# Tokens sorted by expert in one masked-expert layer of a fused decoder kernel

**Profiler page.** One profiled execution on the slowest core, in us unless ns is written; L12 is line 12 of the kernel. 1 busy time (PEld: TensorE's weight loads), 2 busy tenths in 40 slices (PEclk: granted clock), 3 DMA queues, 4 the chain that ended last, 5 costly groups with the idle time before them and its releaser, 6 DMA issues. The chain is left out here.

```text
span 1916.8 us, 32156 instructions
## 1 busy us (share of the span) xinstructions
PE 1604.5 (84%) x11677; PEld 1182.8 (62%) x11677; DVE 1411.8 (74%) x2370; ACT 802.5 (42%) x1261; POOL 528.5 (28%) x594
## 2 busy tenths in 40 slices
PE   7899999999898986465858779899995998898864
PEld 5678888888784663122536445687773885645631
DVE  3299999999565855899487764556684995657697
ACT  3367666766232545333234312433342002425544
POOL 2234443433242511577112103200000330414200
PEclk9899999999898988688979989999997999998985
DMA  3000000000000000000100020000001220010000
GB/s 149 28 29 27 25 25 27 20 26 14 12 1 13 2 8 36 0 0 0 47 3 2 28 110 4 12 18 12 12 19 55 73 70 28 4 59 2 1 1 23
DMA packets 18145, 49.24 MB, mean 26 GB/s; under 512 B 2035, under 2 KB 8436, under 8 KB 16886
## 3 DMA queue, kind: packets, MB, share of 16 engines
q1 hardware_dynamic: 18038, 47.78, 7.3%
HBM read 46.73 MB, written 1.05 MB: 25 GB/s over the span
## 5 line engine op out<-in xcount | busy, mean ns | idle before, releaser
L2183 DVE SCALAR_TENSOR_TENSOR arena<-psum,arena 128x1016 f32<-128x1016 f32 (+2 forms) x240 | 303.4, 1265 | 35.9 <-ACT arena L2120 30.2
L902 DVE TENSOR_REDUCE limits<-psum 128x4 f32<-128x512 f32 (+2 forms) x256 | 147.9, 619 | 81.7 <-PE psum L757 49.2
L2029 PE MATMUL psum<-ssm_XT_hi,ssm_split 128*128 128x512 f32 x640 | 194.6, 407 | 11.7 <-POOL ssm_split L1988 5.7
L870 ACT ACTIVATE PT<-psum 128x1024 f32<-128x1024 f32 x112 | 108.6, 1021 | 115.0 <-PE psum L788 115.0
L2029 PEld LDWEIGHTS psum<-ssm_XT_hi,ssm_split 128*128 128x128 f32 x640 | 116.3, 192 | 37.0 <-POOL ssm_split L1988 10.9
L2120 ACT ACTIVATE arena<-psum,arena 128x1024 f32<-128x1024 f32 x80 | 89.1, 1114 | 106.0 <-PE psum L2029 104.7
L2606 PE MATMUL psum<-expert,x 128*128 128x256 f16 x1024 | 114.0, 276 | 16.7 <-POOL expert L2592 16.7
L757 PE MATMUL psum<-K,QR 32*128 32x256 f32 (+1 forms) x320 | 118.4, 443 | 7.8 <-DVE limits L902 6.4
L2783 POOL TENSOR_TENSOR fed<-dtx,b_all 128x1024 f32<-128x1024 f32 x32 | 103.2, 3243 | 65.1 <-DVE state L2852 33.4
L2606 PEld LDWEIGHTS psum<-expert,x 128*128 128x128 f16 x1024 | 101.1, 99 | 29.5 <-issue 16.8
L2619 DVE SCALAR_TENSOR_TENSOR acc<-psum,gate_now,acc 128x256 f32<-128x256 f32 x256 | 111.9, 483 | 7.7 <-PE psum L2606 7.6
(11 more groups left out here) (446 smaller groups left out, 3857.8 us busy)
## 6 DMA issues: line engine op xcount, KB each, us to landing
expert_mask<-in_expert_masks SPq DMA_DIRECT2D x32, 256.0 KB, 2.6
arena<-in_ssm_in SPq DMA_DIRECT2D x16, 384.0 KB, 3.0
arena<-in_L_xattn SPq DMA_DIRECT2D x1, 5120.0 KB, 15.8
arena<-in_ssm_in SPq DMA_DIRECT2D x16, 256.0 KB, 3.0
arena<-in_L_ffn SPq DMA_DIRECT2D x1, 2592.0 KB, 8.9
arena<-in_L_xattn SPq DMA_DIRECT2D x2, 1280.0 KB, 9.6
arena<-in_L_ffn SPq DMA_DIRECT2D x1, 2176.0 KB, 8.4
ssm_gated<-in_ssm_z SPq DMA_DIRECT2D x4, 512.0 KB, 5.8
```

The source lines that it names most:

```text
L870: nc.scalar.activation(PT[:, u % 2, 2 * k:2 * k + 2, :, :].rearrange("p r h q -> p (r h q)"), p.psum[:, (2 + 2 * k) * 512:(4 + 2 * k) * 51 ...
L902: ins = nc.vector.tensor_reduce(limits[:, u % 2, r, :, k], score_bank(r)[:, :].rearrange("p (h k) -> p h k", h=4)[:, :, lo:hi], AX.X, ALU. ...
L2029: ins = nc.tensor.matmul(bank[tile_bank(r, tile) + half][:, :], w_part(tile, kw, c), x_part(kx, c, slice(half * 512, (half + 1) * 512)), s ...
L2183: ins = nc.vector.scalar_tensor_tensor(out[:, :, ago:], product[:, :, :P - ago], tap, out[:, :, ago:], ALU.mult, ALU.add)
```

**Timings so far.**

| | before |
|---|---|
| median of 3 runs | 1918.61 us (1918.14 to 1919.21) |
| the profiled execution's own time | 1918.69 us |
| its span in the trace | 1916.8 us |
| mean granted TensorE clock | 0.921 |
| busy: PE, DVE, ACT, POOL | 84%, 74%, 42%, 28% |

**Task.**

```python
def _L2_ffn_ref(x, weight, scale, expert_masks, router_w):
    logits = jnp.einsum('bsd,ed->bse', x, router_w)
    probs = jax.nn.softmax(logits, axis=-1)
    top1_w = jnp.max(probs, axis=-1)
    top1_idx = jnp.argmax(probs, axis=-1)
    w_q = jnp.clip(jnp.round(weight / THRESH), -1.0, 1.0)
    w_scaled = w_q * scale[:, None]
    def body(out, inputs):
        e_idx, mask_e = inputs
        y = jnp.einsum('bsi,oi->bso', x, w_scaled * mask_e)
        sel = (top1_idx == e_idx)[..., None]
        out = jnp.where(sel, y * top1_w[..., None], out)
        return (out, None)
    out, _ = jax.lax.scan(body, out0, (jnp.arange(E), expert_masks))
    return out
...
    x = _layernorm(x + _L2_ffn_ref(x, L2_ffn_weight, L2_ffn_scale, L2_ffn_expert_masks, L2_ffn_router_w), axis=-1)
```

**Change tried.** The sublayer becomes one block ahead of the epilogue. After the router, two matmuls with constant matrices count the tokens of each expert; VectorE works out each token's place in an order sorted by expert, and makes a 0/1 permutation matrix (8 tiles of 128 x 1024, fp16). Sixty-four matmuls bring x, in two fp16 parts, into that order and transposed. In sorted order each of the 8 tiles meets only a run of experts, so 39 (= 32 + 8 - 1) pairs of expert and tile suffice. Which they are depends on the data: VectorE writes a list of offsets, and PE and DVE each read two entries per step into registers, with which the operands are addressed. Each product is added to the sum of its tile times a 0/1 column that tells which slots belong to the expert. The masks are multiplied in by VectorE, two experts ahead of the router's softmax, six after the list, and 24 within the steps; all 32 stay in SBUF. ScalarE makes the transposed permutation (Abs, then Relu, of the distance between place and slot), and 128 matmuls bring the sum, again in two fp16 parts, back to the order of the tokens. The gate, the scale and the residual are applied tile by tile. Loops are unrolled. The layer's packed weights grow by 1,032 columns.

```diff
     if name == "L2_ffn":
-        return [("router", rows(i[pre + "router_w"].T)), ("weight", rows(i[pre + "weight"].T)), ("scale", everywhere(i[pre + "scale"]))]
+        return [("router", rows(i[pre + "router_w"].T)), ("weight", rows(i[pre + "weight"].T)), ("scale", everywhere(i[pre + "scale"])),
+                ("positions", everywhere(np.arange(T, dtype=np.float32))), ("slots", np.arange(T, dtype=np.float32).reshape(B, P).T)]
...
 def masked_experts(p):
...
+    E, RING = 32, 4
+    STEPS = E + B - 1
     mask_loaded = (s.mask_loaded0, s.mask_loaded1, s.mask_loaded2, s.mask_loaded3)
+    with ExitStack() as ctx, nc.Block(no_gpsimd_drain=True) as block:
         sb = lambda name, shape, dt=F32: ctx.enter_context(nc.sbuf_tensor(name, shape, dt))
+        x16 = sb("x16", [P, 2, B, D], F16)
+        rounded = sb("rounded", [P, DC * D])
         ternary = sb("ternary", [P, DC * D], F16)
+        mask = sb("expert_mask", [P, RING, DC * D])
+        experts = sb("experts", [P, DC, E * D], F16)
...
+        sorted_x = [[sb(f"sorted_x{part}{c}", [P, T], F16) for c in range(DC)] for part in range(2)]
         acc = sb("acc32", [P, B, D])
+        acc16 = x16
+        scaled = rounded[:, :].rearrange("p (b n) -> p b n", b=2)
+        router = p.wc("router", DC)
+        positions, slots = p.w("positions"), p.w("slots")
...
+        tiles = [(part, c, half) for part in range(2) for c in range(DC) for half in range(2)]
+        sorted_tile = lambda n: sorted_x[tiles[n][0]][tiles[n][1]][:, tiles[n][2] * 512:(tiles[n][2] + 1) * 512]
+        by_tile = lambda n: bank[n][:, :]
+        EARLY, WAITING = 2, 6
+        why = "experts and tiles are counted, so every entry of the list lies within these bounds"
+
+        @block.sync
+        def _(sync):
+            for e in range(E):
+                if e == RING:
+                    p.load_next(sync)
+                if e >= RING:
+                    sync.wait_ge(s.expert_ready.sem, s.expert_ready.at(e - RING))
+                sync.dma_start(mask[:, e % RING, :].rearrange("p (c n) -> p c n", c=DC), p.dram["expert_masks"][e]
+                               ).then_inc(mask_loaded[e % RING].up(16), 16)
+
+        @block.gpsimd
+        def _(pool):
+            nc.gpsimd.memset(acc[:, :, :], 0.0).then_inc(s.sum_cleared.up(), 1)
+
+        @block.tensor
+        def _(pe):
...
+            pe.wait_ge(s.onehot_ready.sem, s.onehot_ready.at(0))
+            onehot = logits[:, :, :].rearrange("p b e -> p (b e)")
+            nc.tensor.matmul(bank[1][:, :B * E], p.c("up_to"), onehot, start=True, stop=True)
+            nc.tensor.matmul(bank[2][:, :B * E], p.c("ones"), onehot, start=True, stop=True).then_inc(s.counts_ready.up(), 1)
+            hold_clock(p, bank[7], 12)
+
+            pe.wait_ge(s.x16_ready.sem, s.x16_ready.at(1))
+            for b in range(B):
+                pe.wait_ge(s.perm_ready.sem, s.perm_ready.at(b))
+                for n, (part, c, half) in enumerate(tiles):
+                    ins = nc.tensor.matmul(bank[n][:, :], x16[:, part, b, c * P:(c + 1) * P], perm[:, b, half * 512:(half + 1) * 512],
+                                           start=(b == 0), stop=(b == B - 1))
+                    if b == B - 1:
+                        ins.then_inc(s.sorted_ready.up(), 1)
+
+            pe.wait_ge(s.sorted_out_act.sem, s.sorted_out_act.at(3))
+            pe.wait_ge(s.sorted_out_dve.sem, s.sorted_out_dve.at(3))
+            pe.wait_ge(s.index_ready.sem, s.index_ready.at(0))
+            for i in range(STEPS):
+                if i == 4:
+                    pe.wait_ge(s.diag_ready.sem, s.diag_ready.at(0))
+                    for b in range(B):
+                        ins = nc.tensor.matmul(bank[4 + b // 4][:, b % 4 * P:(b % 4 + 1) * P], p.c("ones"), diag[:, b, :], start=True, stop=True)
+                    ins.then_inc(s.pos_psum.up(), 1)
+                of_expert = nc.values_load(index[0:1, 0, i:i + 1], engines=[mybir.EngineType.PE], min_val=0, max_val=(E - 1) * D, skip_runtime_bounds_check_because=why)
+                of_tile = nc.values_load(index[0:1, 1, i:i + 1], engines=[mybir.EngineType.PE], min_val=0, max_val=T - P, skip_runtime_bounds_check_because=why)
+                pe.wait_ge(s.expert_ready.sem, s.expert_ready.at(min(i, E - 1)))
+                if i >= 4:
+                    pe.wait_ge(s.product_taken.sem, s.product_taken.at(i - 4))
+                for part in range(2):
                     for c in range(DC):
+                        ins = nc.tensor.matmul(bank[i % 4][:, :D], sorted_x[part][c][:, bass.ds(of_tile, P)], experts[:, c, bass.ds(of_expert, D)],
+                                               start=(part == 0 and c == 0), stop=(part == 1 and c == DC - 1))
+                ins.then_inc(s.product_ready.up(), 1)
+
+            pe.wait_ge(s.perm_turned.sem, s.perm_turned.at(B - 1))
+            pe.wait_ge(s.pos_ready.sem, s.pos_ready.at(0))
+            pe.wait_ge(s.sum_split.sem, s.sum_split.at(1))
+            for j in range(B // 2):
+                for half in range(2):
+                    b = 2 * j + half
+                    for k in range(B):
+                        for part in range(2):
+                            ins = nc.tensor.matmul(bank[4 + j][:, half * D:(half + 1) * D], perm[:, k, b * P:(b + 1) * P], acc16[:, part, k, :],
+                                                   start=(k == 0 and part == 0), stop=(k == B - 1 and part == 1))
+                ins.then_inc(s.y_ready.up(), 1)
+
+        @block.scalar
+        def _(act):
+            nc.scalar.preload_act_table(ACT.Exp)
+            nc.scalar.copy(x16[:, 0, :, :], p.X[:, :, :]).then_inc(s.x16_ready.up(), 1)
+            act.wait_ge(s.dt_ready.sem, s.dt_ready.at(0))
+            nc.scalar.activation(probs[:, :, :], logits[:, :, :], ACT.Exp).then_inc(s.exp_ready.up(), 1)
+            for n in (0, 2, 4, 6):
+                act.wait_ge(s.sorted_ready.sem, s.sorted_ready.at(n))
+                nc.scalar.copy(sorted_tile(n), by_tile(n)).then_inc(s.sorted_out_act.up(), 1)
+            act.wait_ge(s.pos_psum.sem, s.pos_psum.at(0))
+            nc.scalar.copy(pos_row[:, :], p.psum[:, 4 * 512:6 * 512]).then_inc(s.pos_ready.up(), 1)
+            act.wait_ge(s.pos_ready.sem, s.pos_ready.at(0))
+            act.wait_ge(s.slots_ready.sem, s.slots_ready.at(0))
+            act.wait_ge(s.sorted_ready.sem, s.sorted_ready.at(7))
+            for k in range(B):
+                p.act_chain.then(act, nc.scalar.activation(distance[:, :], pos_row[:, :], ACT.Abs, bias=before_slot[:, k:k + 1]))
+                ins = nc.scalar.activation(perm[:, k, :], distance[:, :], ACT.Relu, scale=-1.0, bias=p.c("ones")[:, 0:1])
+                ins.then_inc(s.perm_turned.up(), 1)
+                act.wait_ge(s.perm_turned.sem, s.perm_turned.at(k))
+            act.wait_ge(s.product_taken.sem, s.product_taken.at(STEPS - 1))
+            nc.scalar.copy(acc16[:, 0, :, :], acc[:, :, :]).then_inc(s.sum_split.up(), 1)
+
+        @block.vector
+        def _(dve):
+            then = lambda ins: p.dve_chain.then(dve, ins)
+            flat = lambda a: a[:, :, :].rearrange("p a b -> p (a b)")
+            then(nc.vector.tensor_scalar(rounded[:, :], p.w("weight"), 2.0, ROUND, ALU.mult, ALU.add))
+            then(nc.vector.tensor_scalar(rounded[:, :], rounded[:, :], -ROUND, 1.0, ALU.add, ALU.min))
+            nc.vector.tensor_scalar(ternary[:, :], rounded[:, :], -1.0, None, ALU.max).then_inc(s.ternary_ready.up(), 1)
+            nc.vector.tensor_copy(iota16[:, :], positions)
+            nc.vector.tensor_scalar(before_slot[:, :], slots, -1.0, None, ALU.mult).then_inc(s.slots_ready.up(), 1)
+
+            def build(e):
+                landed = mask_loaded[e % RING]
+                dve.wait_ge(landed.sem, landed.at(e // RING * 16 + 15))
+                if e == 0:
+                    dve.wait_ge(s.ternary_ready.sem, s.ternary_ready.at(0))
+                nc.vector.tensor_tensor(experts[:, :, e * D:(e + 1) * D], ternary[:, :].rearrange("p (c n) -> p c n", c=DC),
+                                        mask[:, e % RING, :].rearrange("p (c n) -> p c n", c=DC), ALU.mult).then_inc(s.expert_ready.up(), 1)
+
+            for e in range(EARLY):
+                build(e)
+            dve.wait_ge(s.tile_ready.sem, s.tile_ready.at(0))
+            scores = bank[0][:, :B * E].rearrange("p (b e) -> p b e", b=B)
+            then(nc.vector.tensor_reduce(top[:, :], scores, AX.X, ALU.max))
+            nc.vector.tensor_tensor(logits[:, :, :], scores, over_last(top[:, :]), ALU.subtract).then_inc(s.dt_ready.up(), 1)
+            dve.wait_ge(s.exp_ready.sem, s.exp_ready.at(0))
...
+            nc.vector.tensor_tensor(logits[:, :, :], logits[:, :, :], over_last(total[:, :]), ALU.is_equal).then_inc(s.onehot_ready.up(), 1)
+            dve.wait_ge(s.x16_ready.sem, s.x16_ready.at(0))
+            nc.vector.tensor_tensor(x16[:, 1, :, :], p.X[:, :, :], x16[:, 0, :, :], ALU.subtract).then_inc(s.x16_ready.up(), 1)
+
```

(130 more changed lines are left out.)

**Effect.** The kernel now needs 1.5% less time.

| | before | after |
|---|---|---|
| median | 1918.49 us (1918.14 to 1919.21, 4 runs) | 1889.18 us (1889.10 to 1889.99, 4 runs) |
| ratio to before | | 0.9849, 95% interval 0.9837 to 0.9861 |
| the profiled execution's own time and span | 1918.69, 1916.8 us | 1889.10, 1886.5 us |
| mean granted TensorE clock | 0.921 | 0.909 |

The kernel is 29.3 us faster. The sublayer went from 140.8 us to 110.3 us: in the timeline of the changed kernel it begins and ends at these two rows (start us, busy us, engine, line, operation).

A forecast was written before the change was run, and what follows sets the result against it. The prediction took VectorE to bound the steps: 38 us ahead of them, 51 us of steps and 23 us behind make 112 us against 140.8, 29 us less, so 1890 us, range 1868 to 1912.

The forecast's parts named there:

- The total: Whole sublayer: 112 us against 140.8, so 29 us less and a kernel time of 1890 us; chance of faster 0.89.
- VectorE bounds the steps: In the 39 steps: VectorE's mask products, additions, register reads and waits set the pace, together 51 us.
- 17 us of matmuls: In the 39 steps: four matmuls each keep TensorE busy 17 us at the old loop's pace.
- 0.45 us a step for VectorE: In each step: two register reads and the waits cost 0.45 us, partly hidden; an estimate without a profile row.
- The way to a slower kernel: In the steps: VectorE's 78 register reads cost about 0.8 us each, unhidden; 103 us of steps, 1942 us; slower 0.08.
- Ahead of the steps: Before the first step: router, softmax, fp16 rest, counts, places and 64 permuting matmuls; the steps start at 38 us.
- Behind them: After the steps: splitting the sum 4.3 us, 128 matmuls, 2 us for the last tiles; 23 us.
- 14 + 3: After the steps: 128 matmuls of 256 columns take 14 us, plus 3 us in case the clock has dropped.
- ScalarE's sixteen passes: Beside the steps: ScalarE's passes take about 1.02 us each and end within the steps.

**Why the prediction came out right in its total and wrong in what bounds a step.**

**The cause of the gain.** The old loop over 256 products, one for each of 32 experts and 8 tiles of tokens, had TensorE busy for 114.0 of its 115.1 us; with the tokens sorted by expert 39 products are left, and they take 52.5 us. That the count of products held the time is shown by the old kernel with 32 products instead of 256 and nothing else altered: its loop fell to 53.7 us and its time from 1918.3 to 1857.1 us (one run). The change doesn't get all of that, because the sorting is paid for: 14.3 us more ahead of the products (20.4 to 34.7 us) and 17.9 us more behind them (5.3 to 23.2 us). 62.6 us saved less 32.2 us paid is 30.4 us in the sublayer, and 29.3 us in the kernel's time, 1918.5 to 1889.2 us.

**The total: right.** 1890 us was forecast, by a sum of 38 us ahead of the steps (a step is one of the 39 products with its addition), 51 us of steps and 23 us behind them. They measured 34.7, 52.5 and 23.2 us.

**VectorE bounds the steps: wrong.** The prediction gave a step with a mask product 1.53 us and one without 0.93 us, all on VectorE, its own two register reads and waits taking 0.45 us of each. In the changed kernel's trace the 24 steps with one took 32.3 us and not 36.7, the 15 without 20.2 us and not 14; in those 15, VectorE is busy 7.2 of 19.4 us. Two misses of about 4 to 6 us with opposite signs made the sum right: that was luck. With VectorE's offsets as constants the steps still took 52.5 us. With TensorE's as constants they took 41.1 us and the kernel 1875.4 us. What sets the pace is TensorE's sequencer: two reads of 0.30 us with the waits around them, four small register operations (0.17 us together) and the issue of four matmuls with their weight loads stand in one line, and a step begins mostly every 1.32 to 1.35 us. The prediction asked what reads cost VectorE and didn't ask what the same reads do to TensorE, for which it only counted 17 us of matmuls. Its 0.45 us a step for VectorE was also too much where there is a mask product to hide the reads behind: once TensorE read nothing, VectorE's additions came 1.00 us apart in those steps (the mask product itself takes 0.68 us, not 0.6) and 0.90 us apart in the others.

**Not the clock.** In the last fifteen steps TensorE was granted 0.50, 1.2 GHz, and the matmuls of a step span 1.03 instead of 0.63 us. That looks like the limit, but steps at the higher level begin 1.35 us apart too; and with half of each step's matmuls left out, at a granted clock of 0.54, the steps still took 43.3 us, more than the 41.1 us with all matmuls and no reads. The mean clock over the steps rose from 0.57 to 0.87 when TensorE's reads were taken out, so the lowered clock went with the gaps.

**Reads rather than register addressing.** With the offsets read once and all 156 matmuls still addressed by registers the kernel took 1875.2 us and the steps 40.9 us, the same as with constants. So the reads, with the small operations that come with each, are worth 11.6 us in the steps and 12.6 us in the sublayer (110.3 to 97.8 us), as the 128 matmuls behind the steps, at a higher granted clock, took 15.4 us instead of 16.5. The medians differ by 14.0 us; what the rest is isn't shown.

**The way to a slower kernel didn't come.** The prediction's case for 1942 us wanted 0.8 us for each of VectorE's 78 register reads, with nothing to hide them, and a further 8 us of steps for which it gave no source. A read lasts 0.30 us, and VectorE's sequencer makes them while the engine computes or waits. The Trainium skill, page "DMA: Bandwidth & Descriptors", section "Latency and other measured facts", states a floor of about 600 ns for a tensor_load; the reads from the list in SBUF here have medians of 0.30 us on both engines, so for this case the trace decides.

**Ahead of the steps, 34.7 us for 38.** The forecast's own terms, 10 us for router and softmax, 2.3 for the fp16 rest, 3.5 for counts and places and 14 for the permutation, make 29.8 us; the other 8 us had no term. The 64 matmuls of the first permutation took 14.0 us, as estimated, at a granted clock of 1.00, behind twelve matmuls whose product nobody reads, put there to keep TensorE busy. The permutation's tiles of 1024 in fp16 started 0.40 us apart on VectorE; the list and the six mask products were done while TensorE permuted or shortly after. From the last permuting matmul to the first step are 5.0 us, and VectorE fills the most of them: it began its four copies of the sorted x at 1490.18 us, 1.3 us after that matmul, because the mask products come first (one waited 0.9 us for its mask to arrive), and ended them at 1492.66. The last 1.1 us are TensorE's two reads for the first step.

**Behind them, 23.2 us for 23.** Splitting the sum took 4.2 us (1.90 us on ScalarE and then 2.29 us on VectorE, one after the other), and 128 matmuls 16.5 us against 14 + 3, with the granted clock at 0.50 before they began and 0.87 on average with the last additions. ScalarE's sixteen passes took 1.15 us each, not 1.02, and ended by 1521.5 us, well within the steps, so that miss cost nothing.

**What to carry to other kernels.**

When a loop's addresses come from a list in memory, count the reads of each engine and put them in line with the issue of its instructions: a sequencer that reads and then issues can set the pace of an engine whose units stand mostly idle. Here a step of four matmuls, 0.44 us at the old loop's pace, took 1.33 us, and "issue" as the only name before the weight loads was the sign of it. Set the products saved (217 of 256, at 0.45 us) against what the rest now costs (1.35 us each) and against the sorting at both ends; and when several terms are estimates, check each by its own row, since a right total can hide two wrong ones.

**What the runs showed of the hardware that was not expected.**

- A register read from SBUF lasts 0.30 us on TensorE's queue and on VectorE's alike. On TensorE it stands in line with the issue of matmuls but not with their execution: steps of 0.63 or 1.03 us of matmuls came every 1.32 to 1.35 us, while during 3.2 us of other matmuls the sequencer made the reads of the next three steps, whose matmuls then ran without a gap. Without the reads the steps were no longer bound by TensorE.
- A simple VectorE operation beside a GpSimd memset took five times as long. In the changed kernel's timeline, at the start of the sublayer:

```profile
1459.12 1.80 POOL L2547 MEMSET acc<- 128x2048 f32 x1 [208.19 <-POOLq L436]
...
1459.16 2.04 DVE L2630 TENSOR_SCALAR rounded<-arena 128x512 f32<-128x512 f32 x1 [2.15 <-PEq L436]
```

  The same operation took 0.416 us in the kernel before, where no memset ran beside it. The Trainium skill, page "GPSIMD Engine Reference", section "Specifications", names SBUF interfaces that GpSimd shares with VectorE, with contention for VectorE's instructions in a 2-port performance mode or with two SBUF inputs. The row would agree if this operation, which has one SBUF input, ran in such a mode; the trace doesn't name the mode, and no run here moved the memset to prove it. VectorE took up the router's scores at 1463.91 us, 1.0 us after TensorE had them ready, so at most about 1 us of the sublayer hangs on it.
